# Diagonal blocks by a VectorE transpose, inverses by one transfer out and eight in

### What is the reference?

```python
mixed = silu(conv(x @ W_qkvz.T))            # q, k: 16 heads x 128; v: 32 heads x 128
def step(state, ts):                        # over the tokens, per head
    q_t, k_t, v_t, g_t, b_t = ts
    state = state * g_t[..., None, None]
    kv_mem = einsum('bhk,bhkv->bhv', k_t, state)
    delta = b_t[..., None] * (v_t - kv_mem)
    state = state + einsum('bhk,bhv->bhkv', k_t, delta)
    return state, einsum('bhk,bhkv->bhv', q_t, state)
...
core = core * rsqrt(mean(core * core)) * (1.0 + norm_w) * silu(z)
return core @ W_out.T
```

### What does the change do?

`scr_a`, its transfers and the two functions of ScalarE that issued them are gone. VectorE's new `spread_blocks` transposes `a_diag` in 32x32 blocks straight into `sub_a`, 1024 columns in one instruction, writing with a stride of 32 elements; each block is read twice, for its two partitions. The order of blocks and parities over the partitions is now (block of 32 rows, parity, part), so `sub_x` leaves in one transfer with 2 KB per partition and enters `xinv` in eight, each into every second partition of a band. The identity has a semaphore of its own, and VectorE finishes the next head's decays after the gates and not before the right side.

```diff
--- before.py
+++ after.py
@@ -176,8 +176,7 @@
         inv_rowsv = inv_rows.rearrange("p (g h s) -> p g h s", g=QUADS, h=2)
 
 
-        scr_a = nc.dram_tensor("scr_a", (PARTS, QB, HALF, HALF), F32).ap()
-        scr_x = nc.dram_tensor("scr_x", (PARTS, QB, HALF // 2, 2, HALF), F32).ap()
+        scr_x = nc.dram_tensor("scr_x", (QB, 2, PARTS, HALF // 2, HALF), F32).ap()
 
 
         s_const, s_x, s_gin = sem("s_const"), [sem(f"s_x_in{h}") for h in range(2)], sem("s_gin")
@@ -208,7 +207,8 @@
         s_ad = sem("s_ad")
         s_a21 = sem("s_a21")
         s_p = sem("s_p")
-        s_aout, s_ain = sem("s_aout"), sem("s_ain")
+        s_at = sem("s_at")
+        s_eye = sem("s_eye")
         s_xfree = sem("s_xfree")
         s_sub = sem("s_sub")
         s_xout, s_xin = sem("s_xout"), sem("s_xin")
@@ -280,7 +280,7 @@
             sp.dma_start(w_tap[1][:], io["w_tap"][1]).then_inc(s_wt_in[1], 16)
             sp.dma_start(wz_raw[:], io["w_z"][0]).then_inc(s_zraw, 16)
             sp.dma_start(w_out[0][:], io["w_out"][0]).then_inc(s_wo[0], 16)
-            sp.dma_start(sub_x[:].rearrange("p c t -> p (c t)"), io["eye"]).then_inc(s_ain, 16)
+            sp.dma_start(sub_x[:].rearrange("p c t -> p (c t)"), io["eye"]).then_inc(s_eye, 16)
 
             def counts(n):
 
@@ -291,7 +291,7 @@
                     "next": value(n.lin(1, 1)), "second": value(n.lin(1, 2)),
                     "conv": value(n.lin(UNITS, UNITS)), "out": value(n.lin(4, -4)) if n.at_least(2) else 0,
                     "step": value(n.lin(1)),
-                    "sub": value(n.lin(SUBS, SUBS)), "x_out": value(n.lin(32, 32)),
+                    "sub": value(n.lin(SUBS, SUBS)), "x_out": value(n.lin(16, 16)),
                 }
 
             def tail_loads():
@@ -324,16 +324,16 @@
                     tail_loads()
 
                 sp.wait_ge(s_sub, at["sub"])
-                for par in range(2):
-                    sp.dma_start(scr_x[:, :, :, par].rearrange("g b c t -> (g b) c t"),
-                                 sub_x[par * 64:par * 64 + 64]).then_inc(s_xout, 16)
+                sp.dma_start(scr_x.rearrange("b a g c t -> (b a g) (c t)"),
+                             sub_x[:].rearrange("p c t -> p (c t)")).then_inc(s_xout, 16)
                 sp.wait_ge(s_xout, at["x_out"])
                 sp.wait_ge(s_xfree, at["x_out"])
                 for b in range(QB):
-                    sp.dma_start(xinv[b * HALF:(b + 1) * HALF, :, b * HALF:(b + 1) * HALF],
-                                 scr_x[:, b].rearrange("g c a t -> (c a) g t")).then_inc(s_xin, 16)
+                    for par in range(2):
+                        sp.dma_start(xinv[b * HALF + par:(b + 1) * HALF:2, :, b * HALF:(b + 1) * HALF],
+                                     scr_x[b, par].rearrange("g c t -> c g t")).then_inc(s_xin, 16)
                 if last >= 1:
-                    sp.dma_start(sub_x[:].rearrange("p c t -> p (c t)"), io["eye"]).then_inc(s_ain, 16)
+                    sp.dma_start(sub_x[:].rearrange("p c t -> p (c t)"), io["eye"]).then_inc(s_eye, 16)
                 else:
                     sp.wait_ge(s_zlo, NK)
                     sp.dma_start(b1c, io["b1"]).then_inc(s_tl, 16)
@@ -355,7 +355,7 @@
 
         @block.gpsimd
         def _(pool):
-            nc.gpsimd.memset(xinv[:], 0.0).then_inc(s_xfree, 32)
+            nc.gpsimd.memset(xinv[:], 0.0).then_inc(s_xfree, 16)
             for tile in (a21[0], a21[1]):
                 nc.gpsimd.memset(tile[:], 0.0).then_inc(s_zero, 1)
             nc.gpsimd.memset(sqsum[:], 0.0).then_inc(s_zero, 1)
@@ -367,7 +367,8 @@
 
             def substitute(n):
 
-                pool.wait_ge(s_ain, n.lin(48, 48))
+                pool.wait_ge(s_eye, n.lin(16, 16))
+                pool.wait_ge(s_at, n.lin(1, 1))
                 for s in range(HAND if n.last() else HALF - 1):
                     c, r = s // 2 + 1, HALF - 1 - s
                     a_col = sub_a[:, s:s + 1, s + 1:].broadcast_to([P, c, r])
@@ -524,23 +525,6 @@
                 nc.scalar.activation(inv1, sums_bank[:], ACT.Ln, bias=eps6).then_inc(s_ln, 1)
                 act.wait_ge(s_ln, n.lin(1, 1))
                 nc.scalar.activation(inv1, inv1, ACT.Exp, scale=-0.5).then_inc(s_rn, 1)
-
-            def blocks_out(n):
-
-                act.wait_ge(s_ad, n.lin(2, 2))
-                if n.at_least(1):
-                    act.wait_ge(s_ain, n.lin(48))
-                nc.scalar.dma_start(scr_a.rearrange("g b s t -> (b s) g t"),
-                                    a_diag[:].rearrange("p h r q t -> p (h r q) t")).then_inc(s_aout, 16)
-
-            def blocks_in(n):
-
-                act.wait_ge(s_aout, n.lin(16, 16))
-                if n.at_least(1):
-                    act.wait_ge(s_sub, n.lin(SUBS))
-                for par in range(2):
-                    nc.scalar.dma_start(sub_a[par * 64:par * 64 + 64].rearrange("p s t -> p (s t)"),
-                                        scr_a.rearrange("g b s t -> (g b) (s t)")).then_inc(s_ain, 16)
 
             def silu_z(n, u):
                 act.wait_ge(s_z, n.lin(4, u + 1))
@@ -615,13 +599,11 @@
                     silu_z(before, 1)
                 silu(n, 4)
                 silu(n, 5)
-                blocks_out(n)
                 if n.at_least(1) and not n.at_least(2):
                     decays(1, range(EARLY, 3 * QUADS))
                 if before is not None:
                     silu_z(before, 2)
                     silu_z(before, 3)
-                blocks_in(n)
                 if before is not None:
                     copy_first(before)
                 silu(n, 6)
@@ -821,11 +803,20 @@
                 dve.wait_ge(s_dec, n.lin(3, 3))
                 dve.wait_ge(s_kqn, n.lin(8, 8))
                 if n.at_least(1):
-                    dve.wait_ge(s_aout, n.lin(16))
+                    dve.wait_ge(s_at, n.lin(1))
                 for half, kq in ((0, kq1v), (1, kq2v)):
                     nc.vector.tensor_tensor(
                         a_diag[:, half], kq[:, :, 1, 0:HALF].unsqueeze(1).broadcast_to([P, REP, QUADS, HALF]),
                         dec[:, :, :, 2 * half * HALF:(2 * half + 1) * HALF], ALU.mult).then_inc(s_ad, 1)
+
+            def spread_blocks(n):
+
+                dve.wait_ge(s_ad, n.lin(2, 2))
+                if n.at_least(1):
+                    dve.wait_ge(s_sub, n.lin(SUBS))
+                rows = a_diag[:].rearrange("p h r q t -> p t (h r q)").unsqueeze(2)
+                nc.vector.transpose(sub_a[:].rearrange("p s t -> p t s"),
+                                    rows.broadcast_to([P, HALF, 2, PARTS])).then_inc(s_at, 1)
 
             def lower_blocks(n):
 
@@ -897,12 +888,11 @@
                 convolve(n, 3)
                 normalize(n)
                 diagonal_blocks(n)
+                spread_blocks(n)
                 lower_blocks(n)
                 if two is not None:
                     add_out(two, (2, 3))
                 p_blocks(n)
-                if not n.last():
-                    finish_decays(n.next())
                 if before is not None:
                     right_side(before)
                 split_z(n)
@@ -911,6 +901,8 @@
                 if before is not None:
                     gate_output(before, 0)
                     gate_output(before, 1)
+                if not n.last():
+                    finish_decays(n.next())
                 if n.at_least(1) and not n.at_least(2):
                     dve.wait_ge(s_diff, QUADS * 6)
                     for u in range(4):
@@ -1120,7 +1112,7 @@
 
             def solve(n, ahead=None):
 
-                pe.wait_ge(s_xin, n.lin(64, 64))
+                pe.wait_ge(s_xin, n.lin(128, 128))
                 for r in range(REP):
                     if n.at_least(1):
                         pe.wait_ge(s_opa, n.lin(4, 4 + r - 1))
@@ -1157,7 +1149,7 @@
                             ins = mm(o_bank[2 * r + j][:, q * P:(q + 1) * P], u1[rows, r, q], p1[rows, n.slot, r, q],
                                      start=(q == 0), stop=False, tile_position=(j * SEQ, 0), skip_group_check=True)
                             if r == 0 and q == 0 and j == 0:
-                                ins.then_inc(s_xfree, 32)
+                                ins.then_inc(s_xfree, 16)
                     pe.wait_ge(s_u2c, n.lin(2, r + 1))
                     for q in range(QUADS):
                         for j in range(2):
@@ -1313,10 +1305,10 @@
     c[:, 4 * P + HALF + 2] = 1e-5 * D
     for par in range(2):
         c[:, 4 * P + HALF + 3 + par] = blk % 2 == par
-    eye = np.zeros((2, P // 2, HALF // 2, HALF), np.float32)
+    eye = np.zeros((QB, 2, PARTS, HALF // 2, HALF), np.float32)
     for par in range(2):
         for col in range(HALF // 2):
-            eye[par, :, col, 2 * col + par] = 1.0
+            eye[:, par, :, col, 2 * col + par] = 1.0
     return c, eye.reshape(P, HALF // 2 * HALF)
 
 
```

### What does the profiler show before the change?

The page is one execution under the profiler, slowest core; times in us unless marked ns, Lnnn a source line. Parts: engine busy times, 40 slices in busy tenths (PEclk is TensorE's granted clock), DMA queues, the critical chain, the costliest instruction groups (busy, mean ns, idle before and its releaser), DMA issues. The chain is left out here.

```text
span 851.7 us, 16981 instructions
## 1 busy us (share of the span) xinstructions
PE 744.6 (87%) x5330; PEld 599.5 (70%) x5330; DVE 612.2 (72%) x1220; ACT 507.0 (60%) x907; POOL 515.9 (61%) x1030
## 2 busy tenths in 40 slices
PE   5977899599989998999798989998989998773788
PEld 4545487578777777787777777877777877662468
DVE  4959568479777876788677878686867885429783
ACT  3776667285838484857485757574838575221662
POOL 3504838683868586858684868486848583593200
PEclk9988999799999998999999999998989999877979
DMA  3102130404050404041413132313220319100001
GB/s 113 42 0 63 26 100 14 112 15 112 0 124 12 111 10 114 12 111 18 105 26 98 22 102 33 90 26 97 50 73 14 88 29 317 33 0 0 2 0 50
DMA packets 119794, 50.39 MB, mean 59 GB/s; under 512 B 104656, under 2 KB 109008, under 8 KB 119376
## 3 DMA queue, kind: packets, MB, share of 16 engines
q1 hardware_dynamic: 84176, 37.37, 17.1%
q10 hardware_dynamic: 35584, 12.59, 7.2%
HBM read 40.51 MB, written 9.44 MB: 59 GB/s over the span
## 5 line engine op out<-in xcount | busy, mean ns | idle before, releaser
L800 DVE SCALAR_TENSOR_TENSOR arena<-bank,w_tap,arena 128x504 f32<-128x504 f32 (+2 forms) x384 | 255.7, 728 | 58.2 <-ACT arena L496 55.5
L377 POOL TENSOR_TENSOR sub_t<-sub_a,sub_x 128x126 f32<-128x126 f32 (+22 forms) x476 | 170.2, 358 | 164.6 <-DMA sub_a<-scr_a 122.5
L379 POOL TENSOR_TENSOR sub_x<-sub_x,sub_t 128x126 f32<-128x126 f32 (+22 forms) x476 | 180.4, 379 | 37.3
L1038 PE MATMUL bank<-x_hi,w_split 128*128 128x512 f32 x512 | 196.1, 432 | 4.4 <-POOL w_split L366 3.8
L1038 PEld LDWEIGHTS bank<-x_hi,w_split 128*128 128x128 f32 x512 | 102.0, 199 | 40.5 <-DVE arena L800 13.4
L1187 PE MATMUL bank<-w_out,core 128*128 128x256 f32 x512 | 125.0, 394 | 5.0 <-DVE attn L886 2.6
L1187 PEld LDWEIGHTS bank<-w_out,core 128*128 128x128 f32 x512 | 99.1, 196 | 21.7 <-DVE attn L886 3.0
L496 ACT ACTIVATE arena<-bank,w_tap 128x512 f32<-128x512 f32 x128 | 85.6, 687 | 40.8 <-PE bank L1038 40.6
L1038 PE MATMUL bank<-x_lo,w_split 128*128 128x512 f32 x256 | 104.4, 408 | 0.0
L1038 PE MATMUL bank<-x_hi,wz_split 128*128 128x512 f32 x256 | 92.6, 414 | 2.9 <-DVE arena L800 2.2
L395 POOL TENSOR_TENSOR sqsum<-sqsum,osq 128x1024 f32<-128x1024 f32 x32 | 76.3, 2385 | 15.9 <-DVE sub_x L774 12.9
(11 more groups left out here) (152 smaller groups left out, 1400.0 us busy)
## 6 DMA issues: line engine op xcount, KB each, us to landing
w_raw<-in_w_qkv SPq DMA_DIRECT2D x16, 512.0 KB, 5.7
sub_a<-scr_a ACTq DMA_DIRECT2D x32, 256.0 KB, 4.3
w_out<-in_w_out SPq DMA_DIRECT2D x16, 257.0 KB, 5.3
wz_raw<-in_w_z SPq DMA_DIRECT2D x16, 256.0 KB, 4.2
sub_x<-in_eye SPq DMA_DIRECT2D x16, 256.0 KB, 3.3
scr_a<-a_diag ACTq DMA_DIRECT2D x16, 256.0 KB, 3.7
scr_x<-sub_x SPq DMA_DIRECT2D x32, 128.0 KB, 2.9
xinv<-scr_x SPq DMA_DIRECT2D x64, 64.0 KB, 2.5
```

The lines of the kernel that those rows point to most:

```text
L377: nc.gpsimd.tensor_tensor(sub_t[:, 0:c, 0:r], a_col, x_row, ALU.mult).then_inc(s_sub, 1)
L379: nc.gpsimd.tensor_tensor(sub_x[:, 0:c, s + 1:], sub_x[:, 0:c, s + 1:], sub_t[:, 0:c, 0:r], ALU.subtract).then_inc(s_sub, 1)
L800: ins = nc.vector.scalar_tensor_tensor(out, pre, w_tap[n.slot][:, blk * TAPS + tap:blk * TAPS + tap + 1], out, ALU.mult, ALU.add)
L1038: ins = mm(out, split[:, a, col(kc)], x[:, kc, x_cols], start=(k == 0), stop=(k == len(terms) - 1))
```

### How fast was the old version?

| | before |
|---|---|
| median of 3 runs | 856.14 us |
| the profiled execution's own time | 853.53 us |
| its span | 851.7 us |
| granted TensorE clock, mean | 0.938 |
| PE busy | 744.6 us (87%) |
| DVE busy | 612.2 us (72%) |
| ACT busy | 507.0 us (60%) |
| POOL busy | 515.9 us (61%) |

### What was expected?

The prediction took TensorE to bound the sixteen heads, its idle time owed to a two-head loop. Gains of 29 us in 14 heads and 6 us in the last made 35 us, 856 to 821 us, range 800 to 843.

### Did it help?

New time over old: 0.9676, so faster.

The changed kernel takes 827.32 us, median of 4 runs (824.1 to 829.5), against 857.59 us of the kernel before (849.0 to 865.08) in the same comparison: a ratio of 0.9676 with a 95% interval of 0.9592 to 0.9761.

What follows compares the result with a forecast made beforehand.

Steps and rivals of the forecast that it cites:

- What bounds the kernel: Sixteen heads: TensorE bounds them, busy 38.12 of 40.44 us; its 2.3 us idle belongs to a loop spanning two heads.
- The transpose's price: VectorE, per head: one transpose of 1024 columns takes 1.8 us, estimated from 0.45 us for 256 columns.
- the way to a slower kernel: Transpose on VectorE: 128-byte write stride makes it four times as long, 7 us; kernel 878 us; chance of slower 0.08.
- When the substitution starts: GpSimd, per head: blocks there at 448.4, identity then awaited to about 451; substitution starts some 6 us earlier.
- The inverses' way: Inverses through DRAM to the solve: longer issue of eight loads in place of four gives back about 2 us.
- The last head: TensorE's wait for inverses, placed in the last head: 6 of its 9.8 us come back.
- ScalarE's copy: ScalarE no longer stands before a transfer's issue with the first solution's copy behind it; no size given.
- So the wait goes and TensorE itself remains: Steady heads: GpSimd's earlier start exceeds TensorE's wait, saving about 2.1 of 2.3 us in 14 heads, 29 us.
- The moved decays: VectorE, per head: decays moved behind the gates make room for the transpose's 1.8 us on top of 31.99 of 40.44.

### Why was the prediction right in its time and wrong in the terms of its sum?

**The main cause.** The changed kernel is 3.2% faster (827.32 against 857.59 us, ratio 0.9592 to 0.9761) because the diagonal blocks reach the substitution 8.3 us sooner (3.15 us after their start instead of 11.49), which takes TensorE's wait for the inverses from 36.3 to 4.1 us and, with the long waits, a part of its time at the lower clock. Of the 27.3 us between the two profiles, 9.7 come from the stretch in which TensorE had waited 9.8 us for the second head's inverses; 11.0 come from the twelve steady heads, 9.3 of them as less busy time of TensorE for the same products; the rest is the start and the end of the kernel. That the lateness of this chain is what cost the time was shown by the kernel before with 20 of its 31 substitution steps, which end it some 9 us sooner: all transfers kept, and 804.2 us. The blocks' new way was not run alone; the inverses' new way alone made the kernel slower (873.12 us), and the changed kernel with the moved decays put back kept its time (828.84 us), so neither of these carries the gain. A part of the gain is given back by a new wait of 33.6 us, also made by the change.

**What bounds the kernel.** It was said that TensorE bounds a head and that its idle time belongs to a loop over two heads, from the blocks through the substitution and the inverses to the solve. Right, by what the runs show: a loop's length of 82.0 us for two heads of the kernel before proves little by itself, as any two heads add up to their own length, but 9 us taken out of its substitution brought the steady heads to 38.5 to 39.2 us, of which TensorE works 38.1 to 38.6.

**The transpose's price.** Estimated at 1.8 us from a transpose of 256 columns, it took 2.12 us for 1024. Per column it was 19% dearer than the small one (2.07 ns against 1.74) and not four times, so the way to a slower kernel did not come. How much of the 19% is the stride in its writes, and how much that it reads each block twice, no run separates. VectorE's busy time in a steady head rose by more than the transpose, from 32.1 to about 34.8 us.

**When the substitution starts.** It was to start some 6 us sooner, held up by the identity. It starts 8.3 us sooner, right behind the transpose, because the whole of the earlier round is sooner too and the identity is already issued at 428.93, before the blocks at 430.79.

**The inverses' way.** It was to give back about 2 us, and the direction was right: with this way alone the kernel before took 873.12 us, 16 us more. In the changed kernel it costs nothing in a steady head: with four loads in place of eight it took 826.54 us, and a head 40.48 us, against 827.32 and 40.5 with the eight.

**The last head.** Its wait for the inverses, taken as the longest, 9.8 us, was to shrink by 6 us. This term rests on a misread place: the 9.8 us stood at the second head's solve. In the last head TensorE had waited 1.9 us for the inverses, and after the change it waits 4.1. From the last head's blocks to the end the kernel is 5.2 us shorter all the same, 4.3 of them busy time of TensorE, and not by the wait that was named.

**ScalarE's copy.** ScalarE was no longer to stand before a transfer with the copy of the first solution behind it. Right, as far as the trace goes: TensorE's wait for this copy, 8.1 us in six waits, is gone.

**"So the wait goes and TensorE itself remains."** This step failed. It put nearly all of the gain, 29 us, into a steady head going from 40.44 to about 38.3 us, and it does not do that: a head of the changed kernel at full clock takes 40.5 us. In the twelve steady heads TensorE's waits were 30.6 us in all before and are 28.8 after. TensorE now stands for 2.3 to 2.5 us in front of the first solve product, because VectorE does the 2.1 us transpose and the 1.7 us of lower blocks before the two output additions that free that product's banks. The additional load on VectorE had been looked at as busy time, for which there was room, and not by who waits for the instructions behind it. With the additions put ahead of the transpose the 33.6 us were gone, with 12.6 us of waiting for the inverses in their place, a steady head took 38.7 us on average, and the kernel 796.57 us. The head that was forecast exists, one reordering further on.

**Why the time was met all the same.** By luck: two gains that the sum had nowhere, or in a wrong place, came in for the one that did not come. The first is the longest wait, counted in the last head and standing at the second: the stretch with it went from 50.2 to 40.5 us, 9.7 less, and the one before it lost 3.9. The second is the spread of the steady heads. The head of 40.44 us that the sum was built on was a good one; the twelve from the fourth head's blocks to the last's averaged 41.9 us, six of them with a granted clock of 0.92 to 0.96, and after the change they average 41.0, four of them with 0.96. These are 11.0 us less, of which 9.3 are busy time, as TensorE does less of its work at 1.2 GHz in place of 2.4. Between them the two make the 24.6 us that went from the second head's blocks to the last's (604.0 to 579.4 us); 5.2 went behind and 2.5 were lost ahead. The whole kernel's granted clock points the same way: as an estimate, its lost share goes from 6.2% of 851.7 us to 4.1% of 824.4, 19 us less, and TensorE is busy 19.4 us less with the same products. The clock was in no term of the sum. So 29 forecast us that did not come, 6 counted in a wrong place, and about 30 measured ones, mostly from elsewhere, made 827 against 821.

**The moved decays.** They were said to make room for the transpose. Put back, the kernel took 828.84 us, 1.5 us more and within the spread of the changed kernel's runs. They matter little either way.

### What carries over to other kernels?

Work moved onto an engine with idle time is not free: look at each instruction behind it in that engine's order, and at who waits for it and how soon; here two additions of 1.3 us, moved ahead of a transpose of 2.1, were worth 31 us. A wait that the profile puts down to "issue" hides its releaser: find it among the semaphores of the waiting line by the end times. When a loop spans several steps, take the sum over as many steps as it spans, and the clock beside it; one clean step shows neither. And look up where the longest wait stands before it gets a term: here it was at the start of the kernel and not at its end.

### What did the runs show of the hardware that was not expected?

- A short wait can be enough for the lower clock, and a longer one may not be. After a wait of 2.35 us the solve's sixteen products took 3.44 us, and after one of 2.49 us, a head later, 2.02. In the kernel before, the wait of 3.36 us had no drop (2.05 us) and that of 4.78 us had one (3.68). In the kernel with the additions ahead, whose steady waits were at most 1.5 us, the stretch from 150 to 650 us ran at a granted clock of 1.00, against 0.96 before and 0.99 after.
- VectorE's transpose wrote 1024 columns of float32 with a stride of 128 bytes in 2.12 us and 256 columns in 0.45 us. The Trainium skill, page "VectorE: DVE Perf Modes", section "The three transpose paths", says that this transpose works on 32x32 blocks only and not across the full 128 partitions. The kernel lives by that: its blocks are 32x32, and the trace shows no transfer left between `a_diag` and `sub_a`.
- Halving the size of a transfer hardly shortens its landing, and its issue has a price of its own: four loads of 64 KB landed in 2.5 us each with 1.94 us of issue, eight of 32 KB in 2.2 us each with 5.14 us. Per issue, the loads into every second partition took 0.61 us against 0.49. Every second partition is not the whole reason: four loads of 64 KB into all partitions of a band, from the same new order in DRAM, took 0.63 us each. Why they are dearer stays open.
